# Token rows gathered three blocks ahead, and both low halves of a weight matrix made on GpSimd

## What was changed

Three things change in the block loop. GpSimd asks for the rows of three blocks before the loop and of block k+3 in round k, after the send of block k-1, and no longer waits there for an earlier send to land. GpSimd makes the low part of both halves of the second matrix, the second half at the end of its round; VectorE no longer makes it. The two semaphores of the low halves become one, which SyncE and TensorE wait on.

```diff
+AHEAD = XSLOTS - 1
...
-        w2_low = [sem(f"w2_low{i}") for i in range(HALVES)]
+        w2_low = sem("w2_low")
...
-                for half in range(HALVES):
-                    sp.wait_ge(w2_low[half], split)
+                sp.wait_ge(w2_low, split)
                 load_w2(e)
...
-            for k in range(2):
+            for k in range(AHEAD):
                 load_block(k)
             pool.wait_ge(blocks_ready, 1)
             for k in range(BLOCKS):
                 e = pool.value_load(block_i[0:1, k:k + 1], min_val=0, max_val=EXPERTS - 1)
-                pool.wait_ge(w2_high, HALVES * k + 1)
-
-                pool.tensor_tensor(idle_p[:, 1:2], idle_p[:, 0:1], idle_p[:, 0:1], ALU.add).then_inc(idle_done, 1)
-                pool.tensor_tensor(w2p[1][:, 0, :, :],
-                                   w2s[:, bass.ds(e % WSLOTS, 1), 0:HC, :].rearrange("p o c n -> p (o c) n"),
-                                   w2p[0][:, 0, :, :].bitcast(F32), ALU.subtract).then_inc(w2_low[0], 1)
-                if k:
-                    send_block(k - 1)
-                if k + 2 < BLOCKS:
-                    if k >= 2:
-
-                        pool.wait_ge(y_sent[k % 2], 16 * (k // 2))
-                    load_block(k + 2)
+                for half in range(HALVES):
+                    pool.wait_ge(w2_high, HALVES * k + half + 1)
+
+                    pool.tensor_tensor(idle_p[:, 1 + half:2 + half], idle_p[:, 0:1], idle_p[:, 0:1], ALU.add
+                                       ).then_inc(idle_done, 1)
+                    pool.tensor_tensor(w2p[1][:, half, :, :],
+                                       w2s[:, bass.ds(e % WSLOTS, 1), half * HC:(half + 1) * HC, :].rearrange(
+                                           "p o c n -> p (o c) n"),
+                                       w2p[0][:, half, :, :].bitcast(F32), ALU.subtract).then_inc(w2_low, 1)
+                    if half == 0:
+                        if k:
+                            send_block(k - 1)
+                        if k + AHEAD < BLOCKS:
+                            load_block(k + AHEAD)
...
-                pe.wait_ge(w2_low[half], k + 1)
+                pe.wait_ge(w2_low, HALVES * k + half + 1)
...
                 gate_units(k, 0)
                 if k:
                     units_rest(k - 1, 1)
-                    w2_rest(e_prev, k - 1)
```

More of the change, by code:

```diff
@@ L1181, in _ @@
             for e in range(WSLOTS, EXPERTS):
-                split = sp.value_load(start_i[0:1, e - WSLOTS + 1:e - WSLOTS + 2], min_val=1, max_val=BLOCKS)
-                sp.wait_ge(w1_low, split * HALVES)
+                split = sp.value_load(start_i[0:1, e - WSLOTS + 1:e - WSLOTS + 2], min_val=1, max_val=BLOCKS) * HALVES
+                sp.wait_ge(w1_low, split)
                 load_w1(e)
                 pass_on_w1(e)
-                for half in range(HALVES):
-                    sp.wait_ge(w2_low[half], split)
+                sp.wait_ge(w2_low, split)
                 load_w2(e)
@@ L1696, in w1_rest @@
                                   w1p[0][:, half, :, :, :].bitcast(F32), ALU.subtract).then_inc(w1_low, 1)
[L1698 to L1702, removed]
             def tokens_rest(k):
@@ L1728, in _ @@
             for k in range(BLOCKS):
-                if k:
-                    e_prev = dve.value_load(block_i[0:1, k - 1:k], min_val=0, max_val=EXPERTS - 1)
                 if k + 1 < BLOCKS:
@@ L1749, in _ @@
             units_rest(BLOCKS - 1, 1)
-            e_prev = dve.value_load(block_i[0:1, BLOCKS - 1:BLOCKS], min_val=0, max_val=EXPERTS - 1)
-            w2_rest(e_prev, BLOCKS - 1)
             rows_out(BLOCKS - 1)
```

## The computation

```python
logits = jnp.einsum('bsd,de->bse', x, router_w) + router_b
top1 = jnp.argmax(jax.nn.softmax(logits, axis=-1), axis=-1)
out = jnp.zeros_like(x)
for i in range(E):                      # E = 8, 2048 tokens, DIM 256, HIDDEN 1024
    h = jnp.einsum('bsd,df->bsf', x, w1[i]) + b1[i]
    a, g = jnp.split(h, 2, axis=-1)
    y = jnp.einsum('bsh,hd->bsd', a * jax.nn.sigmoid(g), w2[i]) + b2[i]
    out = out + jnp.where((top1 == i)[..., None], y, 0.0)
```

## The kernel as it stood

| | |
|---|---|
| median of 3 runs | 861.19 us (857.79 to 865.34) |
| profiled execution | 861.2 us, span 859.2 us |
| TensorE matmul busy | 640.5 us, 75% of the span |
| VectorE busy | 563.6 us, 66% |
| ScalarE busy | 394.0 us, 46% |
| GpSimd busy | 300.4 us, 35% |
| mean granted TensorE clock | 0.878 of full speed |

### One profiled run, no edit

One profiled execution on the slowest core, in us unless ns is written; L12 is line 12 of the kernel. 1 busy time (PEld: TensorE's weight loads), 2 busy tenths in 40 slices (PEclk: granted clock), 3 DMA queues, 4 the chain that ended last, 5 costly groups with the idle time before them and its releaser, 6 DMA issues. The chain is left out here.

```text
span 859.2 us, 15257 instructions
## 1 busy us (share of the span) xinstructions
PE 640.5 (75%) x5888; PEld 524.2 (61%) x5888; DVE 563.6 (66%) x931; ACT 394.0 (46%) x611; POOL 300.4 (35%) x267
## 2 busy tenths in 40 slices
PE   0018859878887996888795675587779779798995
PEld 0014349766666895666674464476668767687884
DVE  7888647777773176888802467685567557587883
ACT  0053305444443361455521236274556556476772
POOL 5401521012324205111133500263536355465663
PEclk9999985598989956999998776698899889899998
DMA  9212752023332103222124931013353332310000
GB/s 243 54 49 104 207 185 73 2 74 92 95 94 81 51 2 111 75 63 71 37 57 122 361 133 66 25 55 138 123 174 114 126 120 70 135 59 29 8 7 0
DMA packets 40454, 79.21 MB, mean 92 GB/s; under 512 B 7755, under 2 KB 27677, under 8 KB 37680
## 3 DMA queue, kind: packets, MB, share of 16 engines
q1 hardware_dynamic: 33024, 61.46, 22.5%
q0 software_dynamic: 5728, 13.65, 5.2%
q10 hardware_dynamic: 1632, 3.15, 1.4%
HBM read 64.23 MB, written 16.74 MB: 94 GB/s over the span
## 5 line engine op out<-in xcount | busy, mean ns | idle before, releaser
L1377 PE MATMUL psum<-w1p,xt 128*128 128x512 f32 x552 | 146.1, 401 | 2.8 <-DVE xt L1706 2.8
L1377 PEld LDWEIGHTS psum<-w1p,xt 128*128 128x128 f32 x552 | 106.5, 193 | 26.2 <-DVE xt L1706 3.6
L1693 DVE TENSOR_TENSOR w1p<-w1s,w1p 128x2048 fp32r<-128x2048 f32 x46 | 106.9, 2327 | 18.7 <-ACT w1p L1478 18.7
L924 DVE TENSOR_REDUCE negm<-ps_attn 128x2 bf16<-128x512 f32 x128 | 83.3, 686 | 39.5 <-PE ps_attn L696 39.1
L641 POOL COPY q<-mrow 8x1024 bf16<-8x1024 bf16 x32 | 33.3, 1040 | 172.4 <-ACT mrow L847 172.4
L1478 ACT ACTIVATE w1p<-w1s 128x2048 fp32r (+1 forms) x46 | 88.2, 1919 | 3.4 <-issue 1.0
L932 DVE TENSOR_TENSOR st<-ps_attn,st 128x512 f32<-128x512 f32 x128 | 81.7, 683 | 5.9 <-PE ps_attn L718 5.7
L1377 PE MATMUL psum<-w2p,ut 128*128 128x256 f32 x552 | 81.9, 302 | 0.8 <-DVE ut L1711 0.8
L694 PE MATMUL ps_attn<-k,q 96*128 96x256 bf16 x256 | 71.0, 305 | 13.6 <-DMA k<-k_scratch 12.5
L853 ACT ACTIVATE st<-st 128x1024 f32<-128x1024 f32 x64 | 67.7, 1060 | 27.3 <-DVE st L932 27.3
L1377 PEld LDWEIGHTS psum<-w2p,ut 128*128 128x128 f32 x552 | 75.8, 208 | 0.9 <-DVE ut L1711 0.9
(11 more groups left out here) (219 smaller groups left out, 1151.1 us busy)
## 6 DMA issues: line engine op xcount, KB each, us to landing
w1s<-in_w SPq DMA_DIRECT2D x8, 2048.0 KB, 9.3
k<-k_scratch SPq DMA_DIRECT2D x192, 64.0 KB, 2.3
w2s<-in_w SPq DMA_DIRECT2D x8, 1024.0 KB, 5.6
rpv<-in_ext_v POOLq DMA_DIRECT2D x32, 128.0 KB, 2.8
rows_scratch<-xh SPq DMA_DIRECT2D x4, 1024.0 KB, 4.4
q_scratch<-parts SPq DMA_DIRECT2D x8, 384.0 KB, 2.9
k_scratch<-parts SPq DMA_DIRECT2D x8, 384.0 KB, 3.8
q<-q_scratch ACTq DMA_DIRECT2D x6, 512.0 KB, 10.6
```

What stands on the lines that cost most here:

```text
L924: dve.tensor_reduce(negm[:, n % 2, 2 * pair:2 * pair + 2], ps[:, pair, :].rearrange("p (b k) -> p b k", b=2), AX.X, ALU.max, negate=True). ...
L1377: ins = pe.matmul(out, x[a][c], w[b][c], start=False, stop=(stop and i == 2 and c == n - 1))
L1693: dve.tensor_tensor(w1p[1][:, half, :, :, :], w1s[:, bass.ds(e % WSLOTS, 1), :, :].rearrange("p o c (a h n) -> p (o c) a h n", a=2, h=HALV ...
```

## Forecast, written ahead of the run

The loop of GpSimd's late gather and ScalarE's high part set the pace; afterwards GpSimd would be as tight as TensorE. 861 - 38 + 4 + 1 = 828, with some of a further 0.6 us going 826; range 812 to 843.

## Measured

Run time went down by 3.6%.

The changed kernel takes 830.32 us (median of 4 runs, 823.92 to 834.33) against 860.72 us before: a ratio of 0.9635, 95% interval 0.9559 to 0.9711. The profiled execution took 829.39 us, with a span of 827.4 us, so its rows are set against a span of 859.2 us before. Times of the kernel before are of its fast executions: three slow ones of the 13 taken beside the first three experiments are left out, and the median of the other ten is 859.2 us.

What follows compares the result with a forecast made beforehand.

Steps and rivals of the forecast that it cites:

- I expect nearly all of the 37.9 us to go: Block loop, last stage: asking three blocks ahead removes TensorE's gather wait, 38 us; the step falls from 13.22 to about 11.3.
- may arrive a little after TensorE wants it: GpSimd's second low part, last in its round, may reach TensorE late: 0.2 us a step, 4 us in all.
- a stretch of GpSimd's operations beside VectorE's: Block loop: GpSimd's round stretches to 13.7 us, giving about 871 us over 20 steps; chance of slower 0.05.
- GpSimd's round of about 10.8 us: Block loop: first low part, send and gather, 7.76 us, plus second low part, 2.41, and small extra instructions: about 10.8.
- 1 us at the end: After the loop: the last low part takes 2.41 us on GpSimd, charged as 1 us.

Runs made afterwards that it cites:

- the first three experiments: Against the kernel before: rows asked three blocks ahead alone, 807.94 us; both low-part halves on GpSimd alone, 861.38; whole change with GpSimd's second low part a memset from block 1, 835.58.

## Looking back

### Why the prediction was right, and where its terms were wrong

826 us was predicted and 830.3 measured, with the cause named: TensorE stood still for gathered token rows, 37.9 us in 14 of 23 blocks, and asking three blocks ahead removes that wait. **The earlier gather is the main cause of the gain:** with it alone the kernel took 807.9 us instead of 859.2, with the move of the low part alone 861.4. But the sum came out near in part by luck, because two terms were too small in opposite directions.

*"I expect nearly all of the 37.9 us to go", a gain of 38 us.* The wait went whole, but the earlier gather was worth 51 us. The term counted the standing still and not what follows it. The kernel before, at one of its long waits (timeline, start us, us, engine, line, operation, idle before):

```profile
699.63 0.69 PE L1368 MATMUL psum<-ident,xb 128*128 128x128 f32 x2 [5.28 <-DMA xb<-rows_scratch,block_ids]
...
700.82 2.91 PE L1377 MATMUL psum<-w2p,ut 128*128 128x256 f32 x12
...
712.04 0.38 PE L1368 MATMUL psum<-ident,xb 128*128 128x128 f32 x2
...
712.62 1.67 PE L1377 MATMUL psum<-w2p,ut 128*128 128x256 f32 x12
```

After 5.28 us without work the same twelve matmuls take 2.91 us instead of 1.67. The granted clock of these stretches of the kernel before (window, us, busy us of each engine with instructions, PEclk, DMA share, GB/s):

```profile
core 0: us, PE busy (x) PEld busy (x) DVE busy (x) ACT busy (x) POOL busy (x), PEclk, DMA share, GB/s
695.00:699.00 4.00, 0.00 (x0) 0.00 (x0) 0.70 (x2) 0.00 (x0) 0.00 (x0) 0.73 0.81 334
699.60:703.50 3.90, 3.87 (x18) 3.88 (x19) 1.12 (x2) 3.15 (x4) 1.73 (x2) 0.50 0.00 0
704.00:708.00 4.00, 4.00 (x24) 3.39 (x24) 2.82 (x3) 1.90 (x3) 3.00 (x3) 1.00 0.02 7
```

The clock was 0.50 for the work right after the wait, the lower of its two levels (1.2 of 2.4 GHz), and 1.00 again from 704 us on. What this costs is read from the same 20 rounds of both kernels, from the first low part of the first round to that of round 21: the kernel before, then the one with the earlier gather alone (columns as above).

```profile
559.72:824.13 264.41, 225.86 (x1259) 195.39 (x1260) 181.83 (x181) 162.72 (x181) 138.88 (x81) 0.93 0.27 94
```

```profile
559.96:773.29 213.33, 212.53 (x1260) 185.90 (x1261) 179.40 (x181) 161.19 (x181) 147.79 (x80) 0.99 0.33 116
```

The 20 rounds became 51.1 us shorter. TensorE's time without work fell by 37.8 us (38.55 to 0.80), in the main the wait that the prediction counted, and its busy time for the same matmuls by 13.3 us (225.86 to 212.53), at a mean granted clock of 0.99 instead of 0.93. That second part was left out of the sum.

*The second low part "may arrive a little after TensorE wants it": 4 us charged in the loop, 1 at the end.* This is the step that failed. The move cost 22.4 us (830.3 against 807.9 us with it left out), and by another way: TensorE waited only 1.5 us for GpSimd's low part, but 14.6 us for VectorE. VectorE's low part of the first matrix, which reads two operands from SBUF, begins beside GpSimd's second low part in most rounds and hardly moves until that is done: 3.63 us or more instead of 2.29 in 19 of 23 rounds, ending 2.15 us after GpSimd's. The gate and the tokens' low part behind it come late, and the step is 11.63 us on average where it is 10.67 us without the move. With GpSimd occupied as long by an operation that only writes, VectorE's part never took more than 2.39 us and the kernel took 816.35 us: about 14 of the 22 us are this collision of reads. The remaining 8.4 us go with GpSimd's occupied time: with that writing operation too, the end of GpSimd's round was late for TensorE by 7.0 us in all. The prediction had named a stretch of GpSimd's operations beside VectorE's as the way to a slower kernel; the low parts on GpSimd kept their 2.4 us, and it was VectorE that was stretched.

*GpSimd's round of about 10.8 us, "as tight as TensorE".* GpSimd stood still for ScalarE's next high part 47.3 us in 22 waits, 1.99 us of a round of 11.57 us that was looked at, so that its own part of that round was 9.6 us. The estimate had the gather's issue at 2.00 us; in the changed kernel its median was 1.03 us. GpSimd was thus not full. It is still a link of the chain that sets the pace: when its second low part ends decides when VectorE's low part, the gate and the tokens' low part can follow, and for these TensorE waits.

*1 us at the end.* From the last block's first low part to the end of the span are 16.7 us after and 13.5 before, 3.1 us more. In the last round GpSimd sends the block before, then makes the last low part. The timeline of the kernel after, in the last round:

```profile
813.26 0.99 POOL L1235 DMA_INDIRECT out<-yo,block_ids  x1
...
814.43 2.37 POOL L1254 TENSOR_TENSOR w2p<-w2s,w2p 128x1024 fp32r<-128x1024 f32 x1
816.94 2.90 PE L1378 MATMUL psum<-w2p,ut 128*128 128x256 f32 x12 [1.01 <-POOL w2p L1254]
```

The last matmuls wait 1.01 us for it, with the send ahead of it on GpSimd. In the kernel before, VectorE made that part from 848.23 on in 1.23 us, while TensorE was still at the half before. The slow clock adds to the wait: these twelve matmuls took 2.90 us at a granted clock of 0.50 (816.9 to 819.9 us) and the twelve before them 2.67 us, where the kernel before took 3.11 us for all 24 at 1.00 (846 to 852 us). Why the clock fell just there is not shown.

### What to carry to other kernels

Price a wait of TensorE's by the wait and by the slow matmuls that may follow it: here a transfer asked for one step earlier removed 37.9 us of waits and gave 51 us. Before work moves from one engine to another that is idle more often, look at what the two would do at the same moment, not at their busy shares: here GpSimd had room, VectorE was relieved by 1.2 us a block, and the move lost 22 us, about 14 of them because two reading operations met. When a change has two parts, run each part alone; here one hid the cost of the other.

### What the runs showed of the hardware

SBUF and PSUM are the core's two on-chip memories; in the rows, operands in PSUM are named psum.

- A VectorE operation with two operands in SBUF and a GpSimd operation that reads SBUF hardly overlap here: one of the two is held. VectorE's low part, begun during GpSimd's, took 3.63 to 3.97 us instead of 2.29 in 18 rounds; a one-element GpSimd addition, begun 0.22 us after VectorE's low part, took 2.12 us instead of 0.18. Mostly it is the one that begins second. Once VectorE's low part began ahead of GpSimd's (575.93 and 576.34 us in the changed kernel), while the issue of a gather still ran on GpSimd, and it was VectorE's that was held, for 4.97 us; what decides in such a case is not shown. VectorE operations with one operand in PSUM were not held: 0.68 us for the gate in both kernels. The Trainium skill, SBUF — State Buffer, section "Who interferes with whom", states this: a VectorE instruction with two SBUF inputs contends with a GpSimd instruction that reads SBUF, not with one that only writes it. The traces agree, with 2.29 us beside a memset.
- GpSimd's issue of an indirect DMA takes longer beside such a VectorE operation as well. The gather's took 1.03 us beside VectorE operations on PSUM in the changed kernel, and 2.03 us in the kernel with the earlier gather alone, where VectorE's low part of the second matrix ran from 705.16 to 706.37 beside it. The same section of the Trainium skill's page SBUF — State Buffer infers that this kind of VectorE operation leaves descriptor generation alone; these indirect DMAs, which also read their list of rows, were slower beside it, and the measurement decides.
